# Layer-norm statistics of the last block moved into the next stage, in three stages of a two-layer model

### What is the reference?

```python
def _ln(x, g, b):
    m = x.mean(-1, keepdims=True)
    v = ((x - m) ** 2).mean(-1, keepdims=True)
    return (x - m) * jax.lax.rsqrt(v + 1e-05) * g + b
...
xa = _ln(x, ln1_g, ln1_b)                      # time mix
k, v, r = mixes of xa with its shift, times att_Wk, att_Wv, att_Wr
x = x + (sigmoid(r) * _wkv(time_decay, time_first, k, v)) @ att_Wo.T
xc = _ln(x, ln2_g, ln2_b)                      # channel mix
kk = jnp.square(jax.nn.relu(xk2 @ ffn_Wk.T))
x = x + jax.nn.sigmoid(xr2 @ ffn_Wr.T) * (kk @ ffn_Wv.T)
...
h = h + _L0_ffn_ref(_layernorm(h, axis=-1), ...)
h = h + _L1_attn_ref(_layernorm(h, axis=-1), ...)
h = h + _L1_ffn_ref(_layernorm(h, axis=-1), ...)   # ternary stage
```

### What was edited?

In all three stages the norm's square root, reciprocal and offset are taken in groups of blocks. In time mix the first block's norm stands ahead of the second block's statistics. The last block's statistics leave the end of time mix and of channel mix; the stage behind takes them on VectorE between its first and its second block, then takes that block's square root on ScalarE (in channel mix between the first and the second block, in ternary inside the second, beside a square root that stood there before).

```diff
 time mix
-        groups = [slice(0, EARLY * BT), slice(EARLY * BT, NT)]
+        groups = [slice(0, BT), slice(BT, EARLY * BT), slice(EARLY * BT, NT)]
...
                 columns(0)
-                rows(1)
+                roots(1)
+                rows(1, group=1)
                 columns(1)
                 keys(0, first=True)
-                roots(1)
+                roots(2)
                 body(0, first=True)
...
                     h_stats.block(dve, chip.h, chip.mv, i)
-                dve.wait_ge(h_stats.done, h_stats.PER * EARLY + 1)
-                norms(0)
+                    dve.wait_ge(h_stats.done, h_stats.PER * (i + 1) + 1)
+                    norms(i)
...
-                norms(1)
+                norms(EARLY)
...
                     dve.wait_ge(s_xu, BT * (i + 1))
-                    x1_stats.block(dve, x1, mv1, i)
+                    if not last:
+                        x1_stats.block(dve, x1, mv1, i)
...
-                results(NB - 1)
-                x1_stats.finish(dve)
+                results(NB - 1, last=True)
+                x1_stats.finish(dve, NB - 1)
 channel mix
+        groups = [slice(0, NT - BT), slice(NT - BT, NT)]
...
-                act.wait_ge(s_var, 1)
-                act.activation(rstd[:, :], rstd[:, :], ACT.Sqrt).then_inc(s_std, 1)
+                def roots(g):
+                    act.wait_ge(s_var, g + 1)
+                    act.activation(rstd[:, groups[g]], rstd[:, groups[g]], ACT.Sqrt).then_inc(s_std, 1)
+
+                roots(0)
...
                 body(0, first=True)
+                roots(1)
                 body(1, second=True)
...
+                def norms(g):
+                    dve.tensor_scalar(rstd[:, groups[g]], mv1[:, groups[g], 1], LN_EPS, None, ALU.add).then_inc(s_var, 1)
+
+                def inverses(g):
+                    dve.wait_ge(s_std, g + 1)
+                    dve.reciprocal(rstd[:, groups[g]], rstd[:, groups[g]]).then_inc(s_inv, 1)
+                    dve.wait_ge(s_inv, g + 1)
...
                 body(0, first=True)
-                with dve.Fori(1, NB - 1, 1) as i:
+                stats.block(dve, x1, mv1, NB - 1, 0)
+                stats.finish(dve, 1)
+                norms(1)
+                body(1)
+                inverses(1)
+                with dve.Fori(2, NB - 1, 1) as i:
                     body(i)
                 body(NB - 1, last=True)
                 low(NB - 1, NH - 1)
                 results(NB - 1)
-                statistics(NB - 1)
-                stats.finish(dve)
+                dve.wait_ge(s_h, BT * NB)
+                stats.finish(dve, NB)
 ternary
+                def deviations(g):
+                    act.wait_ge(s_var, 2 * (g + 1))
+                    act.activation(root[:, :, groups[g]], root[:, :, groups[g]], ACT.Sqrt).then_inc(s_std, 1)
...
                         if q == 2 and not first:
                             root_mean(i - 1, second)
+                            if second:
+                                deviations(1)
...
                 body(0, 0, first=True, early=True)
+                stats.start(dve)
+                stats.block(dve, chip.h, chip.mv, NB - 1, 0)
+                stats.finish(dve, 1)
+                variances(1)
                 body(1, 1, early=True)
+                scales(1)
                 with dve.Fori(1, NB // 2 - 1, 1) as n:
```

More of the change, by code:

```diff
@@ L2213, in body @@
                     if ahead >= 2:
-                        rows(i + 2, group=1 if first else None)
+                        rows(i + 2, group=2 if first else None)
                     gates(i, first)
@@ L2267, in _, with results @@
                 h_stats.finish(dve)
-                norms(1)
+                norms(EARLY)
                 def flat(tile):
                     return tile.rearrange("p b s -> p (b s)")
-                def results(i):
+                def results(i, last=False):
                     dve.wait_ge(s_x1, BT * (i + 1))
@@ L2647, in statistics @@
                     dve.wait_ge(s_h, BT * (i + 1))
-                    stats.block(dve, chip.h, chip.mv, i)
+                    stats.block(dve, chip.h, chip.mv, i, i + 1)
+                def norms(g):
[4 more added lines that the diff above has]
+                    dve.wait_ge(s_inv, g + 1)
                 def body(i, first=False, last=False):
@@ L2676, in weights_low @@
                         dve.tensor_tensor(w_lo[n], w_raw[n], w_hi[n].bitcast(F32), ALU.subtract).then_inc(s_wlo, 1)
-                dve.tensor_scalar(rstd[:, :], mv1[:, :, 1], LN_EPS, None, ALU.add).then_inc(s_var, 1)
+                norms(0)
                 dve.memset(xc[:, :, :, 0:1], 0.0).then_inc(s_edge, 1)
-                dve.wait_ge(s_std, 1)
-                dve.reciprocal(rstd[:, :], rstd[:, :]).then_inc(s_inv, 1)
-                dve.wait_ge(s_inv, 1)
+                inverses(0)
                 rows(0, first=True)
@@ L2723, in ternary_stage @@
         scale = sb("scale3", [P, NT])
+        groups = [slice(0, NT - BT), slice(NT - BT, NT)]
+        stats = TileStats("h_stats3", sb, sem)
         s_var = sem("ternary_variance")
@@ L2877, in body @@
                             root_mean(i - 1, second)
-                act.wait_ge(s_var, 2)
-                act.activation(root[:], root[:], ACT.Sqrt).then_inc(s_std, 1)
+                            if second:
+                                deviations(1)
+                deviations(0)
                 for kt in range(KT):
@@ L2948, in body, with variances, scales @@
                             results(i - 1, 1 - parity)
[L2950 to L2956, removed]
+                def variances(g):
+                    dve.tensor_copy(root[:, 0, groups[g]], chip.mv[:, groups[g], 1]).then_inc(s_var, 1)
+                    dve.tensor_scalar(root[:, 1, groups[g]], chip.mv[:, groups[g], 1], LN_EPS, None, ALU.add).then_inc(s_var, 1)
+                def scales(g):
+                    dve.wait_ge(s_std, g + 1)
+                    dve.scalar_tensor_tensor(out=scale[:, groups[g]], in0=root[:, 1, groups[g]], scalar=EPS, in1=root[:, 0, groups[g]],
+                                             op0=ALU.mult, op1=ALU.add).then_inc(s_pd, 1)
+                    dve.wait_ge(s_pd, 2 * g + 1)
+                    dve.reciprocal(scale[:, groups[g]], scale[:, groups[g]]).then_inc(s_pd, 1)
+                    dve.wait_ge(s_pd, 2 * g + 2)
+                variances(0)
+                scales(0)
                 rows(0, 0, early=True)
```

### Where does the old version spend its time?

The page is one execution under the profiler, slowest core; times in us unless marked ns, Lnnn a source line. Parts: engine busy times, 40 slices in busy tenths (PEclk is TensorE's granted clock), DMA queues, the critical chain, the costliest instruction groups (busy, mean ns, idle before and its releaser), DMA issues. The chain is left out here.

```text
span 1943.9 us, 29804 instructions
## 1 busy us (share of the span) xinstructions
PE 1619.2 (83%) x9856; PEld 1370.7 (71%) x9856; DVE 1468.5 (76%) x2914; ACT 1029.3 (53%) x1708; POOL 280.1 (14%) x228
## 2 busy tenths in 40 slices
PE   1066786659999789999999999938998599996998
PEld 1034454648788689999999999924554488885887
DVE  8958889658687657777777777748999678775766
ACT  0068886424344335444444445428887455544776
POOL 0000000017501004334334333210000000000000
PEclk9577987559999889999999999969999799997999
DMA  6244433414746383526544354230000100000001
GB/s 187 86 164 163 163 139 121 137 50 86 157 170 176 140 341 73 148 50 190 161 131 95 67 156 132 59 97 1 1 0 0 49 1 0 0 0 1 23 22 44
DMA packets 104162, 183.62 MB, mean 94 GB/s; under 512 B 27296, under 2 KB 82336, under 8 KB 99440
## 3 DMA queue, kind: packets, MB, share of 16 engines
q1 hardware_dynamic: 87024, 161.66, 25.4%
q0 software_dynamic: 17024, 20.53, 6.3%
HBM read 269.37 MB, written 70.14 MB: 175 GB/s over the span
## 5 line engine op out<-in xcount | busy, mean ns | idle before, releaser
L110 PE MATMUL p_r<-xs_hi,w_r 128*128 128x256 f32 x1248 | 355.4, 285 | 8.7 <-DMA w_r<-w_split 8.7
L112 PE MATMUL p_r<-xs_hi,w_r 128*128 128x256 f32 x1248 | 351.8, 282 | 0.0
L111 PE MATMUL p_r<-xs_lo,w_r 128*128 128x256 f32 x1248 | 351.7, 282 | 0.0
L110 PEld LDWEIGHTS p_r<-xs_hi,w_r 128*128 128x128 f32 x1248 | 235.7, 189 | 9.1 <-issue 9.1
L111 PEld LDWEIGHTS p_r<-xs_lo,w_r 128*128 128x128 f32 x1248 | 235.8, 189 | 0.0
L112 PEld LDWEIGHTS p_r<-xs_hi,w_r 128*128 128x128 f32 x1248 | 235.7, 189 | 0.0
L1897 ACT ACTIVATE lin_r<-p_r,b 128x256 f32<-128x256 f32 x312 | 130.1, 467 | 154.2 <-issue 126.9
L1800 POOL DMA_INDIRECT h_acc<-y_out,slot_token x78 | 127.7, 1637 | 357.2 <-ACT y_out L1885 300.8
L2109 PE MATMUL p_j<-xa,wm_f 128*128 128x512 f32 (+1 forms) x384 | 169.3, 599 | 1.8 <-ACT gate L2199 1.8
L1952 DVE SCALAR_TENSOR_TENSOR g_r<-p_r,b,lin_r 128x256 f32<-128x256 f32 x156 | 68.4, 480 | 95.7 <-ACT lin_r L1897 95.6
L2109 PEld LDWEIGHTS p_j<-xa,wm_f 128*128 128x128 f32 x384 | 73.0, 192 | 89.9 <-issue 89.6
(11 more groups left out here) (403 smaller groups left out, 4514.0 us busy)
## 6 DMA issues: line engine op xcount, KB each, us to landing
w_r<-w_split SPq DMA_DIRECT2D x78, 2048.0 KB
w_r<-w_split SPq DMA_DIRECT2D x39, 1024.0 KB
w_split<-chunk_a SPq DMA_DIRECT2D x16, 1024.0 KB, 5.0
w_split<-chunk_s SPq DMA_DIRECT2D x16, 1024.0 KB
chunk_a<-in_w SPq DMA_DIRECT2D x16, 512.0 KB, 3.4
chunk_s<-in_w SPq DMA_DIRECT2D x16, 512.0 KB, 3.7
b<-in_b_out SPq DMA_DIRECT2D x39, 128.0 KB, 2.1
h<-in_x SPq DMA_DIRECT2D x4, 1024.0 KB, 8.0
```

Of the source, the lines that this page charges most:

```text
L110: pe.matmul(out, w_hi, m_hi, start=(first and k == 0), stop=False)
L111: pe.matmul(out, w_hi, m_lo, start=False, stop=False)
L112: mm = pe.matmul(out, w_lo, m_hi, start=False, stop=(last and k == n - 1))
```

### How fast was the old version?

| what | value |
|---|---|
| time, median of 3 runs | 1935.57 us (1933.47 to 1937.45) |
| the profiled execution's own time, and its span | 1945.67 us, 1943.9 us |
| TensorE busy | 1619.2 us (83%) |
| VectorE busy | 1468.5 us (76%) |
| ScalarE busy | 1029.3 us (53%) |
| mean granted TensorE clock | 0.908 of full speed |

### What happened to the run time?

Change in run time: -0.22%.

The changed kernel takes 1932.54 us (median) against 1937.2 us before (19 runs each; the 1935.57 us further up are from three of them): ratio 0.9978, 95% interval 0.9972 to 0.9985, or 4.3 us less (2.9 to 5.4). Timed again beside other kernels on one chip it gave 0.9987 (0.9977 to 0.9997), 2.5 us less (0.6 to 4.5). It is faster, by about 0.2%; no change was forecast.

The account below looks back on a forecast made before the run. VectorE alone was taken to hold the stage barriers, TensorE to set the pace inside channel mix. Terms -4.0 + 3.4 + 0.6 + 0.3 = +0.3 us, no change that counts: 1935.7 us predicted, between 1931.5 and 1939.0.

Parts of the forecast that it names:

- the price of bringing them back: Cost set against the 4.0 us gained: +3.4 and +0.6 us in channel mix, +0.3 us at time mix's start.
- Removed, -4.0 us: Ends of time mix and channel mix: the last block's statistics, 2.0 us each, leave the path.
- Stall of TensorE behind the first block of channel mix, +3.4 us: Second block's first relu waits for statistics, variance, table load and square root; TensorE stands still about 3.4 us.
- its route to a faster kernel: Channel mix: table loaded ahead of the wait, stall only some 1 us, near 1931.5 us; faster by over 0.2% had 0.17.
- The sigmoid's second table load, +0.6 us: Channel mix: the next sigmoid loads its table again, 0.6 of 1.28 us on the path.
- Start of time mix, up to +0.3 us, from regrouping its norms: Second group's square root delays VectorE's statistics about 3.6 us, using up its later 3.65 us wait; may lose 0.3 us.
- Ternary stage, 0: Ternary: square root shares a table load, VectorE's idle time between blocks takes the moved statistics; no cost in the sum.
- a clock that falls in the stall: Channel mix: TensorE's granted clock falling in the stall would push the time to 1940 us; slower had 0.13.

### Why the forecast of no change missed

The main cause of the gain is the one that the prediction named: the statistics of the last block, 2.05 us at each of two barriers, held all other engines, and they left. In the trace VectorE's last update of the rows in time mix ends 3.31 us ahead of its first instruction of channel mix before and 1.24 us after, and at the end of channel mix these are 3.69 and 1.63 us. With both statistics left out and nothing in their place the kernel was 5.6 us faster (3.5 to 7.6). What was wrong is the price of bringing them back, forecast at 4.3 us in all and 2.1 us in the traces, and TensorE's clock, for which the sum had no term. The time itself lies at the low end of the range that was given (1931.5 to 1939.0 us).

- **Removed, -4.0 us.** Right: -4.1 us measured.
- **Stall of TensorE behind the first block of channel mix, +3.4 us.** The mechanism was right and the size was off. The second block's first relu does stand behind VectorE's statistics and ScalarE's new square root, and TensorE does wait for the first block's last low part (idle 1.68 us <-DVE `hid_lo`). But the prediction put the square root's table load of 1.28 us behind the wait for the variance. It ran 1552.41 to 1553.69 us, and the square root then waited another 2.89 us for VectorE. So the relu came 2.6 us late (5.43 us for 2.79) and not 4.3 us. The stall is 2.1 us, in the changed kernel and in the one with this move alone (each by the delay of the relus), which is the forecast 3.4 us less the load. The Trainium skill, "ScalarE: Activation LUTs", section "Table sets: the hidden batching unit", says that a compiler pass puts the load before every activation that needs one. The trace agrees with the order, and shows that a wait can stand between the two. The prediction had named this case, with a stall of some 1 us, as its route to a faster kernel, at 1931.5 us.
- **The sigmoid's second table load, +0.6 us.** Wrong: 0.0. The fourth and fifth relu of that block stand 3.67 us apart with the load and without; ScalarE had that much idle time.
- **Start of time mix, up to +0.3 us, from regrouping its norms.** No loss: with the regrouping the first scan starts 27.14 or 27.15 us behind the stage's start in three records, without it 27.12 to 28.57 us in eight. The regrouping alone measured 0.9990 (0.9980 to 1.0000), with nearly the same median and a time mix that is not shorter, so a gain is not shown either.
- **Ternary stage, 0.** Right for the work: with one slow stretch of TensorE in both, the stage takes 169.65 us in a record of the kernel before and 169.51 us in the changed one. What the sum lacked is the clock: in 3 of 4 records with the old barriers TensorE fell back to its lower level for one more stretch about 17 us into this stage (granted clock 0.52; 10 matmuls in 3.40 us instead of 23), and the stage took 171.3 to 171.4 us. In 7 records with a barrier moved, shorter or longer, it never did. An estimated 1.3 us of the gain may come from that.
- **Clock in channel mix, no term.** The prediction named a clock that falls in the stall as a way to a slower kernel. It fell ahead of the stall, at the last step of the first block (granted clock 0.53 to 0.62), in all four records with a shorter barrier ahead of this stage and in none of the seven others; some 0.9 us were lost there.

So -4.1 + 2.1 = -2.0 us is shown by the traces, about -3.3 us with the ternary stage's clock and -2.4 us with that of channel mix too, against -4.3 (-5.4 to -2.9) and -2.5 (-4.5 to -0.6) measured. What lies beyond -2.0 us stays open. That the change causes the ternary stage's share is suggested by these counts, but not shown: a kernel with 2.05 us of statistics added at the end of channel mix lost nothing (1.0000, 0.9991 to 1.0009), so it is not that a shorter idle time keeps the clock up. TensorE was idle 8.0 to 13.3 us at that barrier in the records without the second stretch, and 10.15 us in those with it and in two without. Why the old timing meets it more often stays open. The Trainium skill, "TensorE: Matmul & The Clock Gate", Part 1, says of a kernel's start that the same kernel measures different numbers of slow matmuls from run to run; the records of the unchanged kernel show the like in the middle of the program, with the stretch in two of three.

### What carries over to other kernels?

Where one engine's last small task holds a barrier between stages, moving it into the next stage gained its whole length at the barrier here (2.07 us, for statistics of 2.0 us); count against it only what the engines there can't hide, and look at which engine's next instruction queues behind the moved task's consumer (here a square root in front of a relu gave back half of the gain). When you add up such a chain, look whether a table load can run ahead of the wait: here one did, and 1.28 us of the forecast hung on it. A difference of 2 us in 1900 is at the size of TensorE's clock changes: compare places inside a stage over several records before a gain is put down to an edit.

### What did the hardware show that was not expected?

ScalarE's table load before the square root started at 1552.41 us, 3.97 us before VectorE even began the instruction that releases that square root (1556.38), so it does not wait for its activation's semaphore here. At another place it did wait: at the end of time mix before, ScalarE was idle for 3.00 us and the load for the logarithm began at 1502.24 us, when `den` was ready at 1502.16 us. What tells the two apart was not tested. After a load the next activation followed within 0.02 us (load 1568.51 for 1.28, activation 1569.80). The Trainium skill, "ScalarE: Activation LUTs", section "What ACT_TABLE_LOAD costs", gives about 1283 ns for the load and about 1380 ns more for a drain; the load agrees, and no drain is seen behind it here, so a switch cost 1.3 us.

TensorE's clock fell for short stretches inside channel mix too, between one and four times in each of the eleven records, each moving all later relus by 1.3 to 1.6 us, with no fewer of them in the changed kernel (four and three) than in the kernel before (three in each of three records).
